# First attention with tiles of 128 keys: thinned context copied together, loads in another order

## The chip, the cores and the metric

One core of a Trainium2 chip runs the whole program. The metric is the device time of one execution in microseconds. The kernel before takes 984.52 us, the median of three runs (982.49 to 987.75).

## What is computed

The program is a small decoder with five blocks behind each other: a first cross attention, causal self-attention, a mixture of experts, an alignment by dynamic time warping, a latent attention and a last mixture. The change lies in the first one. 128 query rows `x` attend to 12,544 context rows of width 256, with 16 heads of width 16, and head h sees only every s-th context row, s in turn 1, 2, 4, 8:

```python
Q = decoder_input @ Wq.T + bq
K = encoder_output @ Wk.T + bk
V = encoder_output @ Wv.T + bv
...
for h in range(NUM_HEADS):
    s = STRIDE_LIST[h]
    K_h = K[:, h, ::s, :]
    V_h = V[:, h, ::s, :]
    scores = jnp.einsum('btd,bsd->bts', Q[:, h], K_h) * scale
    attn = jax.nn.softmax(scores, axis=-1)
    head_outs.append(jnp.einsum('bts,bsd->btd', attn, V_h))
```

The context's squared row norms, which the alignment needs much later, are made beside it.

## The kernel before

Heads of one stride form a group g (0 to 3, stride 2^g), so group g has 12,544 / 2^g keys. The context arrives transposed (`ctxT`, features on the partitions) in 14 chunks of `LCH` = 896 rows, in two buffers by turns.

*First pass.* Each chunk makes four parts (`PARTS`, line 38): two of group 0 with 448 keys each, one of group 1 with 448 keys taken at stride 2, and one that holds group 2 (224 keys, stride 4) and group 3 (112 keys, stride 8) side by side. A part n goes through five steps:

- `project(n)` on PE: the keys and values of its four heads, in PSUM bank n % 3. The moving operand is the chunk itself, read with the group's stride (L1022).
- `take_part(n)` on ACT: keys with their bias to SBUF (L548), values with theirs (L554), and behind it up to two rows of norms (`square_rows`, L560).
- `top(n)` on PE: scores of all queries against the keys, four heads in banks 4 to 7 (L1036). It waits until DVE has taken the tops of part n - 1.
- `take_tops(n)` on DVE: the largest score per query and head over the part's columns (L735).
- `turn_values(n)` on PE: values turned in tiles of `KT` = 112 keys into bank 3 (L1046), which `store_values(n)` on DVE copies to `vals` (L745).

PE runs `project(n)`, `top(n - 2)`, `turn_values(n - 2)` in this order; DVE `take_tops(n)`, `store_values(n)`. A matmul of fp32 shows as two instructions in the trace, so a projection of two halves of the features counts x4.

*Score pass.* With the row maxima known, the scores are made anew, transposed, in tiles of 112 keys and quads of four tiles (`QUADS`, 53 of them). `score(m)` on PE writes two pairs of banks (L1074), ACT makes exp of each pair (L577, 1024 elements a partition), `attend(m)` on PE multiplies them with the stored values (L1083). Three pairs of banks go round, so `score(m + 1)` waits for the first exp of quad m.

*The start and SP's queue.* SP issues `x`, three constants, the weights `xw_kv`, `xw_q`, `xw_o`, the bias `b_o`, two context chunks and the first norm rows (lines 312 to 333). GpSimd puts the weights into the layout of the groups when all four of `xw_in` are there (L494, L499); PE then makes the queries (L1010). ACT issues the small biases `b_kv` and `b_q` (twelve DMAs) before the square root of the layer norm (L531). Later, SP loads chunk q when the parts of chunk q - 2 are projected, and seven norm rows when ACT has squared the seven before. After the scores of group 0, SP loads the weights of the second block into the space of its keys.

Of the kernel before, what the change touches and what calls it, by code (L numbers as in the profile page):

```python
# [11 lines left out]
ALU = mybir.AluOpType  # L12
# [3 lines left out]
P = 128  # L16
# [9 lines left out]
KT = 112  # L26
LCH = 8 * KT
# [5 lines left out]
TILES = [k // KT for k in KEYS]  # L33
TILE_AT = [sum(TILES[:g]) for g in range(XG + 1)]
HALF = LCH // 2
PARTS = [[(0, 0, HALF, 0)], [(0, HALF, HALF, 0)], [(1, 0, HALF, 0)], [(2, 0, LCH >> 2, 0), (3, 0, LCH >> 3, LCH >> 2)]]
NPART = 4 * NLCH
TOPS = [2 * NLCH, NLCH, NLCH, NLCH]
TOP_AT = [sum(TOPS[:g]) for g in range(XG + 1)]
NF = NCTX // P // NLCH  # L40
QUADS = [(g, t, min(4, TILES[g] - t)) for g in range(XG) for t in range(0, TILES[g], 4)]
FIRST_QUADS = TILES[0] // 4
# [46 lines left out]
def build_program(nc, a):  # L89

    ctx = ExitStack()
    with ctx:
# [31 lines left out]
        vals = region(KEY_AT[XG], TILE_AT[XG] * VW, parts=KT)  # L124
        at = KEY_AT[XG] + TILE_AT[XG] * VW
        values = [region(at + n * HALF, HALF) for n in range(3)]
        ctxT = [region(at + 3 * HALF + n * DC * LCH, DC, LCH) for n in range(2)]
        probs = [region(at + n * 1024, 2, 4 * P, parts=KT) for n in range(5)]
        assert at + 3 * HALF + 2 * DC * LCH <= ARENA and at + 5 * 1024 <= ARENA
# [142 lines left out]
        def signal(*names):  # L272
            for n in names:
                S[n] = sem(n)

        signal("const_in", "x_in", "xw_in")
# [4 lines left out]
               "norm_rows_in", "norms_ready", "norm_parts_ready", "q_ready", "q_blocks",  # L281
# [29 lines left out]
        def _(sp):  # L311
            sp.dma_start(x[0][:, :], a["x"]).then_inc(S["x_in"], 16)
            sp.dma_start(ident[:, :], a["ident"]).then_inc(S["const_in"], 16)
            sp.dma_start(causal[:, :], a["causal"]).then_inc(S["const_in"], 16)
            sp.dma_start(shift[:, :], a["shift"]).then_inc(S["const_in"], 16)
            for t, n in ((w_kv_in, "xw_kv"), (w_q_in, "xw_q"), (w_o, "xw_o")):
                sp.dma_start(t if n != "xw_o" else t[:, :, :], a[n].rearrange("(c p) n -> p c n", p=P)).then_inc(S["xw_in"], 16)
            sp.dma_start(b_o[:, :], a["xb_o"].broadcast_to((P, D))).then_inc(S["xw_in"], 16)
# [4 lines left out]
            def load_norm_rows(n):  # L323
                if n >= 1:

                    sp.wait_ge(S["norms_ready"], NF * n)
                sp.dma_start(norm_rows[:, :, :], rows_src[:, n * NF:(n + 1) * NF, :]).then_inc(S["norm_rows_in"], 16)
# [7 lines left out]
            load_ctxT(0)  # L335
            load_ctxT(1)
            load_norm_rows(0)
# [149 lines left out]
        def _(pool):  # L487
# [3 lines left out]
            pool.wait_ge(S["xw_in"], 16 * 4)  # L491
# [9 lines left out]
            nc.gpsimd.memset(vals.rearrange("p (n w) -> p n w", w=XD + 1)[:, :, XD:XD + 1], 1.0).then_inc(S["vals_ones"], 1)  # L501

# [25 lines left out]
        def _(act):  # L528
# [7 lines left out]
            act.wait_ge(S["b_q_clear"], 1)  # L536
            for h in range(XH):
                act.dma_start(b_q[HR * h:HR * h + XD, :], a["xb_q"][XD * h:XD * (h + 1), :]).then_inc(S["xb_in"], 16)
            ln_std(0)
            act.wait_ge(S["keep_ready"], 4)  # L540

            def take_part(n):
                q, u = divmod(n, 4)

                act.wait_ge(S["proj_ready"], n + 1)
                for g, lo, num, col in PARTS[u]:
                    to = KEY_AT[g] + q * (LCH >> g) + lo
                    last = nc.scalar.activation(keys[:, to:to + num], bank[:, n % 3, col:col + num], ACT.Identity, scale=keep[:, 4:5], bias=b_keys[:, g:g + 1])  # L548
                last.then_inc(S["keys_ready"], 1)
                if n >= 3:  # L550

                    act.wait_ge(S["values_turned"], n - 2)
                for g, lo, num, col in PARTS[u]:
                    last = nc.scalar.activation(values[n % 3][:, col:col + num], bank[:, n % 3, col:col + num], ACT.Identity, bias=b_kv[:, g:g + 1])  # L554
                last.then_inc(S["values_ready"], 1)

            def square_rows(q, lo, hi):
                for f in range(q * NF + lo, q * NF + hi):
                    act.wait_ge(S["norm_rows_in"], 16 * (q + 1))
                    nc.scalar.activation(norm_rows[:, f % NF, :], norm_rows[:, f % NF, :], ACT.Square, accum_out=norms[:, 0, f:f + 1]).then_inc(S["norms_ready"], 1)  # L560
# [6 lines left out]
            square_rows(NLCH - 1, 4, 6)  # L567
            square_rows(NLCH - 1, 6, NF)

            for k in range(2 * len(QUADS)):  # L570
                g, t, num = QUADS[k // 2]
# [5 lines left out]
                nc.scalar.activation(probs[k % 5][:, :, 0:num * P], bank[0:KT, pair_at:pair_at + 2, 0:num * P], ACT.Exp, scale=XD ** -0.5).then_inc(S["probs_ready"], 1)  # L577
# [112 lines left out]
        def _(dve):  # L690
# [39 lines left out]
            def take_tops(n):  # L730
                q, u = divmod(n, 4)
                dve.wait_ge(S["tops_ready"], n + 1)
                for g, lo, num, col in PARTS[u]:
                    slot = TOP_AT[g] + (2 * q + u if g == 0 else q)
                    last = nc.vector.tensor_reduce(maxes[:, :, slot:slot + 1], bank[:, 4:8, col:col + num], AX.X, ALU.max)  # L735
                last.then_inc(S["tops_taken"], 1)

            def store_values(n):
                q, u = divmod(n, 4)
                dve.wait_ge(S["values_turned"], n + 1)  # L740
                for g, lo, num, col in PARTS[u]:
                    tiles = num // KT
                    first = TILE_AT[g] + (q * (LCH >> g) + lo) // KT
                    slot = col // KT
                    last = nc.vector.tensor_copy(vals[:, first * VW:(first + tiles) * VW].rearrange("p (n w) -> p n w", w=XD + 1)[:, :, 0:XD],  # L745
                                                 bank[0:KT, 3, slot * P:(slot + tiles) * P].rearrange("p (n w) -> p n w", w=HR)[:, :, XD:HR])
                last.then_inc(S["vals_stored"], 1)
# [249 lines left out]
        def _(pe):  # L997
# [16 lines left out]
            def project(n):  # L1014
                q, u = divmod(n, 4)
                if u == 0:
# [3 lines left out]
                for g, lo, num, col in PARTS[u]:  # L1020
                    for c in range(DC):
                        last = nc.tensor.matmul(bank[:, n % 3, col:col + num], w_kv[:, c, g * P:(g + 1) * P],  # L1022
# [344 lines left out]
```

## Time and profile before

| | |
|---|---|
| median of three runs | 984.52 us |
| the profiled execution | 980.01 us, of which its span is 978.2 |
| first pass over the context | first `top` 20.88 us, last 204.54 |
| score pass | first score 210.56 us, last values about 338.8 |
| the other four blocks and the alignment | from about 344 us to the end |
| busy share of the span | PE 70%, DVE 50%, ACT 35%, POOL 4% |

The profile is that of one execution. Its windows view gives the busy time of each engine in a stretch and the granted clock of PE (1.00 is full speed); the chain of waits follows the end back to what released each step; the groups give the mean duration of like instructions; the timeline shows single instructions with what they waited for in brackets.

### The profile page before, as it was taken

How to read it: one execution, taken by the hardware profiler on the slowest of the kernel's cores; microseconds unless marked ns; L12 is line 12 of the kernel's file. 1: busy time of each engine (PE TensorE's matmuls, PEld its weight loads, DVE VectorE, ACT ScalarE, POOL GpSimd, SP SyncE). 2: the span in 40 equal slices, each digit the busy share in tenths (PEclk: the TensorE clock that was granted, in tenths of full speed). 3: DMA queues.
4: the chain of work that ended last, by engine and by line, in shares of the span. 5: the costliest groups of instructions: out<-in, count | busy, mean ns of one | idle time of the engine just before them, and what ended most of it. 6: DMA issues, size and time to landing. Idle time of an engine off the chain costs nothing.

```text
span 978.2 us, 14715 instructions
## 1 busy us (share of the span) xinstructions
PE 686.3 (70%) x5770; PEld 437.0 (45%) x5770; DVE 492.3 (50%) x885; ACT 345.9 (35%) x696; POOL 37.9 (4%) x22
## 2 busy tenths in 40 slices
PE   5999999979989878796969953333324566600877
PEld 3454554447767637463436532222222343400464
DVE  2666666640000053624026788888889971122414
ACT  2665665648878714211531200000003432200321
POOL 1000000000000000004000000000007000000000
PEclk9999999979999985997985555555555679855755
DMA  5434434200060080800995453333927978710100
GB/s 174 136 129 151 151 122 143 101 14 3 4 247 6 4 308 6 317 7 8 304 318 156 142 139 93 95 97 94 275 68 241 333 247 264 246 37 11 46 0 6
DMA packets 86367, 128.22 MB, mean 131 GB/s; under 512 B 7898, under 2 KB 70302, under 8 KB 86233
## 3 DMA queue, kind: packets, MB, share of 16 engines
q1 hardware_dynamic: 66714, 112.48, 36.7%
q10 hardware_dynamic: 19488, 14.53, 4.9%
q8 instruction: 46, 0.75, 0.3%
q0 software_dynamic: 96, 0.26, 0.1%
q14 instruction: 23, 0.19, 0.1%
HBM read 98.11 MB, written 29.14 MB: 130 GB/s over the span
## 4 chain that ended last, share of the span: by engine, by line
PE 42%; DVE 29%; ACT 8%; DVEq 7%; DMA 6%; issue 5%; SPq 1%; POOL 0%; POOLq 0%; ACTq 0%
DVE arena L903 9%; PE bank L1074 7%; PE bank L1022 6%; DVE maxes L735 6%; PE bank L1222 6%; PE bank L1036 6%; ACT arena L577 5%; DVEq L946 5%; DVE arena L907 5%; PE bank L1186 2%; PE bank L1236 2%; DMA arena<-in_ctx 2%; DVEq L948 2%; DVE arena L948 2%; PE bank L1202 2%
## 5 line engine op out<-in xcount | busy, mean ns | idle before, releaser
L903 DVE TENSOR_TENSOR_SCAN arena<-arena,bank 64x197 f32<-64x197 f32 x191 | 119.3, 625 | 76.8 <-PE bank L1236 42.8
L1236 PE MATMUL bank<-arena,shift 128*64 128x1 f32 x380 | 70.5, 255 | 105.8 <-DVE arena L903 105.6
L735 DVE TENSOR_REDUCE maxes<-bank 128x4 f32<-128x1792 f32 (+2 forms) x70 | 107.8, 1557 | 64.4 <-PE bank L1036 64.4
L577 ACT ACTIVATE arena<-bank 112x1024 f32<-112x1024 f32 (+1 forms) x106 | 101.7, 1012 | 33.5 <-PE bank L1074 33.5
L1236 PEld LDWEIGHTS bank<-arena,shift 128*64 128x64 f32 x380 | 54.3, 203 | 132.6 <-DVE arena L903 128.1
L1253 PE MATMUL bank<-arena,tri 128*128 128x256 f32 x196 | 74.3, 530 | 53.3 <-DMA arena<-in_ctx 43.6
L1022 PE MATMUL bank<-arena,w_kv 128*128 128x448 f32 (+1 forms) x280 | 106.6, 518 | 0.0
L1222 PE MATMUL bank<-arena,w_kv 128*128 128x196 f32 (+1 forms) x176 | 80.5, 570 | 13.1 <-DMA query_blocks<-norms_d 8.9
L1253 PEld LDWEIGHTS bank<-arena,tri 128*128 128x128 f32 x196 | 47.4, 261 | 79.9 <-DMA arena<-in_ctx 57.2
L644 ACT ACTIVATE arena<-arena,choice_consts 128x1568 f32<-128x1568 f32 x8 | 13.5, 1693 | 171.5 <-DVE arena L925 170.6
L1074 PE MATMUL bank<-query_blocks,arena 32*112 32x128 f32 x1680 | 62.8, 285 | 12.8 <-issue 3.5
L907 DVE TENSOR_TENSOR arena<-arena 64x196 f32<-64x196 f32 x190 | 67.7, 356 | 6.5
L771 DVE RECIPROCAL small<-bank 128x16 f32<-128x16 f32 x1 | 0.3, 256 | 128.3 <-PE bank L1099 128.3
L1074 PEld LDWEIGHTS bank<-query_blocks,arena 32*112 32x112 f32 x1680 | 51.3, 176 | 28.4 <-ACT arena L577 21.3
L1022 PEld LDWEIGHTS bank<-arena,w_kv 128*128 128x128 f32 x280 | 50.4, 196 | 27.4 <-issue 27.4
L548 ACT ACTIVATE arena<-bank,b_keys,keep 128x448 f32<-128x448 f32 (+2 forms) x70 | 42.6, 629 | 56.1 <-PE bank L1022 55.6
L1036 PE MATMUL bank<-arena,query_blocks 32*128 32x448 f32 (+2 forms) x560 | 56.2, 488 | 7.2 <-DVE maxes L735 5.3
L948 DVE CAST arena<-arena 128x1 f32 x127 | 19.5, 154 | 77.5 <-issue 77.5
L1083 PE MATMUL bank<-arena 112*17 112x128 f32 x1680 | 56.8, 276 | 0.2 <-ACT arena L577 0.2
L664 ACT ACTIVATE arena<-bank 128x512 f32<-128x512 f32 x49 | 28.9, 594 | 63.1 <-PE bank L1253 63.1
L1222 PEld LDWEIGHTS bank<-arena,w_kv 128*128 128x128 f32 x176 | 37.4, 253 | 24.0 <-DMA query_blocks<-norms_d 9.9
L560 ACT ACTIVATE norm_rows<-norm_rows 128x256 f32<-128x256 f32 x98 | 40.0, 415 | 22.9 <-DMA norm_rows<-in_ctx 22.9
(190 smaller groups left out, 786.5 us busy)
## 6 DMA issues: line engine op xcount, KB each, us to landing
arena<-in_ctxT SPq DMA_DIRECT2D x14, 896.0 KB, 4.7
norm_rows<-in_ctx SPq DMA_DIRECT2D x14, 896.0 KB, 4.4
arena<-in_ctxT SPq DMA_DIRECT2D x32, 392.0 KB
arena<-in_ctx SPq DMA_DIRECT2D x49, 256.0 KB, 3.9
prefix_d<-arena SPq DMA_DIRECT2D x49, 256.0 KB, 3.0
cost_d<-arena SPq DMA_DIRECT2D x27, 344.8 KB, 3.5
arena<-cost_d ACTq DMA_DIRECT2D x10, 788.0 KB, 7.6
dist_d<-arena ACTq DMA_DIRECT2D x32, 197.0 KB, 5.1
```

The source lines that it names most:

```text
L577: nc.scalar.activation(probs[k % 5][:, :, 0:num * P], bank[0:KT, pair_at:pair_at + 2, 0:num * P], ACT.Exp, scale=XD ** -0.5).then_inc(S["p ...
L735: last = nc.vector.tensor_reduce(maxes[:, :, slot:slot + 1], bank[:, 4:8, col:col + num], AX.X, ALU.max)
L903: nc.vector.tensor_tensor_scan(cost_ring[0:TL, at:at + TW], pair[0:TL, :], dist_ring[n][0:TL, s % TU * TW:(s % TU + 1) * TW], bank[0:TL, 4 ...
L907: nc.vector.tensor_tensor(pair[0:TL, 1:TW], cost_ring[0:TL, at + 1:at + TW], cost_ring[0:TL, at:at + TB], ALU.min).then_inc(S["pair_ready" ...
L948: nc.vector.tensor_copy(marks[:, j:j + 1], picks_of[:, bass.ds(mark, 1)]).then_inc(S["marks_ready"], 1)
L1022: last = nc.tensor.matmul(bank[:, n % 3, col:col + num], w_kv[:, c, g * P:(g + 1) * P], ctxT[q % 2][:, c, lo:lo + (num - 1) * (1 << g) + 1 ...
L1036: last = nc.tensor.matmul(bank[:, 4 + h, col:col + num], queries[rows_h, g, :], keys[rows_h, of:of + num], start=True, stop=True)
L1074: last = nc.tensor.matmul(bank[0:KT, at_bank, j * P:(j + 1) * P], keys[rows_h, of:of + KT], lowered[rows_h, g, :], start=True, stop=True)
L1083: last = nc.tensor.matmul(bank[HR * h:HR * h + XD + 1, 6, g * P:(g + 1) * P], vals[:, at_v + h * (XD + 1):at_v + (h + 1) * (XD + 1)], prob ...
L1222: nc.tensor.matmul(bank[:, n % 4, lo:hi], xm2T[:, c, :], ctxT_ring[n % 4][:, c, lo:hi], start=(c == 0), stop=False)
L1236: nc.tensor.matmul(bank[0:TL, 4 + s % 2, 0:1], shift[:, 0:TL], cost_ring[:, at:at + 1], start=True, stop=True).then_inc(S["hopped"], 1)
L1253: last = nc.tensor.matmul(bank[:, 2 + i % 2, b * D:(b + 1) * D], tri[:, :], ctx_ring[i % PR][:, b, :], start=True, stop=True)
```

## The change

- The context of groups 2 and 3 is thinned first: GpSimd copies every fourth column of a chunk into `thin[2]`, every eighth into `thin[3]`, close together. Two chunks fill a part of 448 keys of group 2, four chunks one of group 3 (the last has 224). PE projects from there without a stride.
- A chunk's 896 keys of group 0 are cut into 512 + 384. `PARTS` is now one list of 53 parts.
- `KT` is 128: 185 tiles in 47 quads. Where a part begins or ends inside a tile, the tile's pieces are turned and stored apart. Quads run on over the borders of groups.
- Norm rows are loaded as four and three rows with a semaphore each; ACT squares them evenly over the parts.
- SP issues `xw_kv` and `xw_q` right behind `x`; GpSimd waits for these two alone. `xw_o` and `b_o` come behind the second chunk with a semaphore of their own, on which the output projection waits. `b_q` is issued by SP between the two chunks, and ACT makes its square root behind the first four biases.

```diff
-KT = 112
-LCH = 8 * KT
+KT = P
+LCH = 896
...
+def part_list():
+
+    parts = []
+    for q in range(NLCH):
+        parts += [(0, q, 0, 512, q * LCH), (0, q, 512, LCH - 512, q * LCH + 512), (1, q, 0, LOT, q * LOT)]
+        if q % 2 == 1:
+            parts.append((2, q, 0, LOT, q // 2 * LOT))
+        if q % 4 == 3 or q == NLCH - 1:
+            parts.append((3, q, 0, (q % 4 + 1) * (LCH >> 3), q // 4 * LOT))
+    return parts
...
-QUADS = [(g, t, min(4, TILES[g] - t)) for g in range(XG) for t in range(0, TILES[g], 4)]
-FIRST_QUADS = TILES[0] // 4
+TILE_LIST = [(g, t, min(KT, KEYS[g] - t * KT)) for g in range(XG) for t in range(TILES[g])]
+QUADS = [TILE_LIST[n:n + 4] for n in range(0, len(TILE_LIST), 4)]
+FIRST_QUADS = -(-TILES[0] // 4)
+NA = 4
...
             sp.dma_start(x[0][:, :], a["x"]).then_inc(S["x_in"], 16)
+            for t, n in ((w_kv_in, "xw_kv"), (w_q_in, "xw_q")):
+                sp.dma_start(t, a[n].rearrange("(c p) n -> p c n", p=P)).then_inc(S["xw_in"], 16)
...
             def load_ctxT(q):
                 if q >= 2:
-                    sp.wait_ge(S["proj_ready"], 4 * (q - 1))
+                    sp.wait_ge(S["proj_ready"], parts_before(q - 2, (0, 1)))
+                    sp.wait_ge(S["thinned"], 2 * (q - 1))
...
             for q in range(2, NLCH):
+                load_norm_rows(q - 1, 0)
                 load_ctxT(q)
-                load_norm_rows(q - 1)
-            load_norm_rows(NLCH - 1)
+                load_norm_rows(q - 1, 1)
...
-            pool.wait_ge(S["xw_in"], 16 * 4)
+            pool.wait_ge(S["xw_in"], 16 * 2)
...
+            for q in range(NLCH):
+                pool.wait_ge(S[f"ctxT_in{q % 2}"], 16 * (q // 2 + 1))
+                for g, of in ((2, q % 2), (3, q % 4)):
+                    if of == 0 and q:
+                        pool.wait_ge(S["proj_ready"], parts_before(q - 1, (g,)))
+                    w = LCH >> g
+                    nc.gpsimd.tensor_copy(thin[g][:, :, of * w:(of + 1) * w], ctxT[q % 2][:, :, 0:LCH:1 << g]).then_inc(S["thinned"], 1)
...
             for n in range(NPART):
                 take_part(n)
-                if n >= 2:
-                    q, u = divmod(n - 2, 4)
-                    square_rows(q, 2 * u, min(2 * u + 2, NF))
+                square_rows(FR * max(0, n - 1) // NPART, FR * n // NPART)
...
+                if g >= 2:
+                    pe.wait_ge(S["thinned"], 2 * (q + 1))
...
+                for c in range(DC):
+                    of = thin[g][:, c, 0:num] if g >= 2 else ctxT[q % 2][:, c, lo:lo + (num - 1) * (1 << g) + 1:1 << g]
+                    last = nc.tensor.matmul(bank[:, n % 3, 0:num], w_kv[:, c, g * P:(g + 1) * P], of, start=(c == 0), stop=(c == DC - 1))
...
+                for slot, (t, p, c, k) in enumerate(slices(n)):
+                    if p:
+                        last = nc.tensor.matmul(bank[p:p + k, 3, slot * P:(slot + 1) * P], values[n % 3][:, c:c + k], ident[:, :], start=True, stop=True)
+                    else:
+                        last = nc.tensor.transpose(bank[0:k, 3, slot * P:(slot + 1) * P], values[n % 3][:, c:c + k], ident[:, :])
```

On PE, the order of the first pass before, from the first chunk on (L1022 `project`, L1036 `top`, L1046 `turn_values`):

```order
L1036 MATMUL bank<-arena,query_blocks 128x448 x4
L1046 MATMUL bank<-ident,arena 112x128 x4
L1022 MATMUL bank<-arena,w_kv 128x224 x2
L1022 MATMUL bank<-arena,w_kv 128x112 x2
L1036 MATMUL bank<-arena,query_blocks 128x448 x4
L1046 MATMUL bank<-ident,arena 112x128 x4
L1022 MATMUL bank<-arena,w_kv 128x448 x2
```

And now, in the second chunk (L1072 `project`, L1083 `top`, L1092 and L1094 `turn_values`):

```order
L1083 MATMUL bank<-arena,query_blocks 128x512 x4
L1094 MATMUL bank<-ident,arena 128x128 x4
L1072 MATMUL bank<-arena,w_kv 128x448 x2
L1083 MATMUL bank<-arena,query_blocks 128x384 x4
L1094 MATMUL bank<-ident,arena 128x128 x3
L1072 MATMUL bank<-arena,w_kv 128x512 x2
L1083 MATMUL bank<-arena,query_blocks 128x448 x4
L1092 MATMUL bank<-ident,arena 64x128
L1094 MATMUL bank<-ident,arena 128x128 x3
```

The projections of 224 and 112 columns are gone; widths of 512, 384 and 448 follow each other, and a `top` of 384 can have a projection of 512 behind it. L1092 is the half tile at a seam.

On SP, the start before:

```order
L312 DMA rows_even<-in_x 128x256
L313 DMA ident<-in_ident 128x128
L314 DMA causal<-in_causal 128x128
L315 DMA shift<-in_shift 128x128
L317 DMA arena<-in_xw_kv 128x2x512
L317 DMA arena<-in_xw_q 128x2x256
L317 DMA w_o<-in_xw_o 128x2x256
L318 DMA b_o<-in_xb_o 128x256
L333 DMA arena<-in_ctxT 128x2x896 x2
L327 DMA norm_rows<-in_ctx 128x1792
```

And now:

```order
L351 DMA rows_even<-in_x 128x256
L353 DMA arena<-in_xw_kv 128x2x512
L353 DMA arena<-in_xw_q 128x2x256
L354 DMA ident<-in_ident 128x128
L355 DMA causal<-in_causal 128x128
L356 DMA shift<-in_shift 128x128
L373 DMA arena<-in_ctxT 128x2x896
L378 DMA b_q<-in_xb_q 16x4 x4
L373 DMA arena<-in_ctxT 128x2x896
L380 DMA w_o<-in_xw_o 128x2x256
L381 DMA b_o<-in_xb_o 128x256
L366 DMA norm_rows<-in_ctx 128x1024
```

The weights of keys and queries moved ahead of the constants, the first chunk two places up, `w_o` and `b_o` behind both chunks, and `b_q` came over from ACT's queue.

## Rows read from the trace of the kernel before

**Rows 1.** Windows view: length, busy (x) of PE, PEld, DVE, ACT, POOL, PEclk, DMA, GB/s.

```profile
31.30:44.62 13.32, 13.03 (x75) 6.68 (x76) 9.01 (x11) 8.07 (x25) 0.00 (x0) 1.00 0.41 140
...
204.00:210.00 6.00, 3.46 (x23) 2.48 (x23) 3.87 (x12) 0.00 (x0) 0.00 (x0) 0.50 0.01 3
...
222.00:245.00 23.00, 21.41 (x640) 17.29 (x640) 0.00 (x0) 19.50 (x22) 0.00 (x0) 1.00 0.02 4
```

**Rows 2.** Chain of waits, first pass: start us, length us, engine and line.

```profile
16.30 4.58 PE bank L1022 x12
...
34.21 0.96 PE bank L1036 x8
...
35.76 2.40 PE bank L1022 x8
...
39.19 2.04 DVE maxes L735
41.36 1.07 PE bank L1036 x8
42.45 2.04 DVE maxes L735
...
204.54 1.56 PE bank L1036 x16
```

**Rows 3.** Groups by line and shape, DVE in the first pass.

```profile
L735 DVE TENSOR_REDUCE maxes<-bank 128x4 f32<-128x1792 f32 x42 | 85.1, 2026 | 53.3 <-PE bank L1036 53.3
...
L745 DVE COPY arena<-bank 112x256 f32<-112x256 f32 x42 | 17.4, 414 | 0.0
L735 DVE TENSOR_REDUCE maxes<-bank 128x4 f32<-128x896 f32 x14 | 15.3, 1093 | 11.1 <-PE bank L1036 11.1
...
L745 DVE COPY arena<-bank 112x64 f32<-112x64 f32 x14 | 3.0, 213 | 0.0
```

**Rows 4.** Timeline of PE, two projections of 448 columns: start us, length us.

```profile
42.81 1.67 PE L1022 MATMUL bank<-arena,w_kv 128*128 128x448 f32 x4
...
45.80 1.74 PE L1022 MATMUL bank<-arena,w_kv 128*128 128x448 f32 x4
```

**Rows 5.** Timeline of the start, all engines: start us, length us.

```profile
3.08 0.47 SPq L317 DMA_DIRECT2D arena<-in_xw_q  x1
...
8.20 1.28 ACT L531 ACT_TABLE_LOAD   x1 [8.20 <-issue]
...
10.92 0.61 POOL L494 COPY w_q<-arena 128x512 f32<-128x512 f32 x1 [9.20 <-DMA b_o<-in_xb_o]
11.28 0.42 DVE L708 COPY ln_outT<-bank 128x256 f32<-128x256 f32 x1 [0.84 <-PE bank L1001]
11.48 1.16 POOL L499 COPY w_kv<-arena 128x512 f32<-128x512 f32 x2
...
12.70 3.60 PE L1010 MATMUL bank<-ln_outT,w_q 128*128 128x128 f32 x16 [1.45 <-POOL w_kv L499]
...
13.96 0.22 DVE L719 TENSOR_REDUCE keep<-ident 128x4 f32<-128x64 f32 x1 [2.26 <-DMA b_q<-in_xb_q]
```

**Rows 6.** DMA issues of the first 230 us: size, median us from issue to landing.

```profile
arena<-in_ctxT SPq DMA_DIRECT2D x14, 896.0 KB, 4.7
...
arena<-in_xw_q SPq DMA_DIRECT2D x1, 256.0 KB, 4.1
...
b_q<-in_xb_q ACTq DMA_DIRECT2D x4, 0.2 KB, 6.7
```

**Rows 7.** DMA issues between 4.5 and 5.0 us.

```profile
arena<-in_ctxT SPq DMA_DIRECT2D x1, 896.0 KB, 8.5
```

**Rows 8.** Timeline of the score pass, one quad: start us, length us.

```profile
219.85 1.14 PE L1074 MATMUL bank<-query_blocks,arena 32*112 32x128 f32 x32
...
220.92 1.07 PE L1083 MATMUL bank<-arena 112*17 112x128 f32 x32
221.06 1.94 ACT L577 ACTIVATE arena<-bank 112x1024 f32<-112x1024 f32 x2 [0.35 <-PE bank L1074]
```

More of the change, by code:

```diff
@@ L123, in build_program @@
         keys = region(0, KEY_AT[XG])
-        vals = region(KEY_AT[XG], TILE_AT[XG] * VW, parts=KT)
+        vals = region(KEY_AT[XG], TILE_AT[XG] * VW)
         at = KEY_AT[XG] + TILE_AT[XG] * VW
[L126 to L129, printed above, removed]
+        values = [region(at + n * 512, 512) for n in range(3)]
+        ctxT = [region(at + 3 * 512 + n * DC * LCH, DC, LCH) for n in range(2)]
+        thin = [None, None] + [region(at + 3 * 512 + 2 * DC * LCH + n * DC * LOT, DC, LOT) for n in range(2)]
+        probs = [region(at + n * 1024, 2, 4 * P) for n in range(5)]
+        assert at + 3 * 512 + 2 * DC * LCH + 2 * DC * LOT <= ARENA and at + 5 * 1024 <= ARENA
         w_kv_in = region(KEY_AT[XG], DC, XG * P)
@@ L535, in _ @@
                     act.dma_start(b_kv[HR * h + XD * k:HR * h + XD * (k + 1), :], a["xb_kv"][XW * k + XD * h:XW * k + XD * (h + 1), :]).then_inc(S["xb_in"], 16)
[L536 to L539, printed above, removed]
+                if h == 1:
+                    ln_std(0)
             act.wait_ge(S["keep_ready"], 4)
             def take_part(n):
-                q, u = divmod(n, 4)
+                g, q, lo, num, first = PARTS[n]
@@ L545, in take_part @@
+                to = KEY_AT[g] + first
                 act.wait_ge(S["proj_ready"], n + 1)
[L546 to L549, printed above, removed]
+                nc.scalar.activation(keys[:, to:to + num], bank[:, n % 3, 0:num], ACT.Identity, scale=keep[:, 4:5], bias=b_keys[:, g:g + 1]).then_inc(S["keys_ready"], 1)
@@ L550, in take_part @@
                 if n >= 3:
                     act.wait_ge(S["values_turned"], n - 2)
[L553 to L560, printed above, removed]
+                nc.scalar.activation(values[n % 3][:, 0:num], bank[:, n % 3, 0:num], ACT.Identity, bias=b_kv[:, g:g + 1]).then_inc(S["values_ready"], 1)
@@ L1031, in top @@
                     pe.wait_ge(S["tops_taken"], n)
-                for g, lo, num, col in PARTS[u]:
-                    of = KEY_AT[g] + q * (LCH >> g) + lo
-                    for h in range(XH):
-                        rows_h = slice(HR * h, HR * (h + 1))
-                        last = nc.tensor.matmul(bank[:, 4 + h, col:col + num], queries[rows_h, g, :], keys[rows_h, of:of + num], start=True, stop=True)
+                for h in range(XH):
+                    rows_h = slice(HR * h, HR * (h + 1))
+                    last = nc.tensor.matmul(bank[:, 4 + h, 0:num], queries[rows_h, g, :], keys[rows_h, of:of + num], start=True, stop=True)
                 last.then_inc(S["tops_ready"], 1)
             def turn_values(n):
-                u = n % 4
                 pe.wait_ge(S["values_ready"], n + 1)
@@ L1043, in turn_values @@
                     pe.wait_ge(S["vals_stored"], n)
-                tiles = sum(num for g, lo, num, col in PARTS[u]) // KT
-                for t in range(tiles):
-                    last = nc.tensor.transpose(bank[0:KT, 3, t * P:(t + 1) * P], values[n % 3][:, t * KT:(t + 1) * KT], ident[:, :])
+                for slot, (t, p, c, k) in enumerate(slices(n)):
[3 more added lines that the diff above has]
+                        last = nc.tensor.transpose(bank[0:k, 3, slot * P:(slot + 1) * P], values[n % 3][:, c:c + k], ident[:, :])
                 last.then_inc(S["values_turned"], 1)
@@ L1106, in _ @@
             for c in range(DC):
+                if c == 0:
+                    pe.wait_ge(S["xo_in"], 32)
                 last = nc.tensor.matmul(bank[:, 4, 0:D], xoT[:, c, :], w_o[:, c, :], start=(c == 0), stop=(c == DC - 1))
```

114 lines of the change are left out of this document (65 added, 49 removed).

## The prediction

> **What bounds the kernel now.** The windows view comes first, for the shape of each stretch. In the first pass over the context one chunk takes 13.32 us, PE is busy for 13.03 of them, DVE for 9.01, ACT for 8.07, at the full granted clock [rows 1]. A busy PE need not be the bound, so the chain of waits is read next. It goes round two rings in turn [rows 2]. One is DVE's: the reduction at 39.19 lasts 2.04, the next `top` follows at 41.36, and the next reduction starts at 42.45. That is 3.26 us from reduction to reduction, because the four score banks exist once: `top` may not write while DVE reads. The other ring is PE's own: after the `top` at 34.21 (0.96) and the turning of the values (0.59, to 35.76) comes a projection of 2.40 us, and only at 38.16 the next `top`, 3.95 later. That projection is the fourth part of a chunk, strides 4 and 8 with 224 + 112 columns. An ordinary one of 448 columns takes 1.67, at stride 2 1.74 [rows 4]. So 336 widely strided columns cost 1.4 times what 448 close ones do. The 55 steps from the first `top` (20.88) to the last (204.54) take 183.7 us [rows 2].
>
> In the score pass a cycle per quad of four key tiles is ACT's 1.94 busy and 0.35 idle, 2.29 us [rows 8]: exp of one pair of banks, then the score matmuls that had waited for the pair, then exp again. It takes 53 cycles.
>
> In the start PE's queries begin at 12.70, behind three GpSimd copies that began at 10.92, when the broadcast of `b_o` had landed [rows 5]. The weights they copy were issued at 3.08 and landed 4.1 later, at 7.2 [rows 5, 6].
>
> **The change, part by part.**
>
> *Parts and thinning.* The thinned context is copied close together by GpSimd, and two chunks' stride-4 columns (four chunks' stride-8 columns) make one projection of 448. The 56 parts become 53: 14 of 512 keys, 14 of 384, 24 of 448, and a last one of 224. Keys are the same (23,520), and a 512 and a 384 balance to two of 448: reduction and `top` both grow with columns ((2026 - 1093) ns for 896 elements, 1.04 ns each [rows 3]; 64 columns more are 256 elements, 0.27, and 0.96 x 64/448 = 0.14 of `top`: the ring is 0.4 longer). So DVE's ring gives 52 steps x 3.26 = 169.5 us. PE's ring for 448 is 0.96 + 0.59 (the chain's pieces) + 1.67 to 1.74 = 3.22 to 3.29, level with DVE's. PE is later in two places of the order: a projection of 512 (1.67 x 512/448 = 1.91) behind a `top` of 384 (0.82 + 0.44 + 1.91 = 3.17 against 3.26 - 0.4 = 2.86) and behind one of 448 (3.46 against 3.26), three times each. That adds (0.31 + 0.20) x 3 = 1.5. 171.0 against 183.7: **-12.7 us**. Ends: PE late by 0.2 at every step (52 x 3.46 = 179.9, -3.8), and no excess at all (-14.2).
>
> The last part has 224 columns where the old one had 336: 448 elements less to reduce at 1.04 ns are 0.47, one reduction and four `top` matmuls fall away, a store more comes in. From the last `top` to the first score I take **-0.8**; between 0 and 1.2 it matters little.
>
> *What hides the rest.* The value turned at a tile's seam costs one more copy of 64 elements (0.21 [rows 3]) in 24 parts. It runs after the reduction while PE writes the next `top` (42.45 - 41.23 = 1.22 of DVE time [rows 2], of which 0.21 for the seam and, between the rows of 64 and 256 elements, 0.35 for three whole tiles are used [rows 3]), so nothing. Without that cover it would be 24 x 0.21 = 5. GpSimd's copies are 448 and 224 elements a partition per chunk. The row of 512 elements took 0.61 [rows 5], so 0.53 + 0.27 = 0.80 of a chunk's 12.2 us on an engine that did nothing there. The trace of before has no GpSimd copy with a step of 16 or 32 bytes; if such reads slow it as they slowed PE, double, and 1.6 is still hidden. The Trainium skill (GPSIMD Engine Reference, Performance pitfalls for Q7 kernels) speaks against such copies: a read with a step over 8 bytes costs about 2.9 cycles an element instead of 1.9. By that the copies are, as an estimate, half as long again, and the sum stays.
>
> *Waits on the queue.* A context load now also waits for GpSimd, and stands on SP behind a half load of norm rows that waits for ACT's squares. Behind that wait are the load for chunk q and so PE's projection. The wait for four of a chunk's seven squares ends about three parts into chunk q-2; the projection is some 3.9 parts x 3.26 = 12.7 us later, and a load lands in 4.7 [rows 6], plus half a norm load of like speed. Some 5 us stay free. ACT, at 8.07 of 13.32, carries the same activations in fewer pieces. The norm rows in halves end ACT waits that nobody waited for: nothing. The doubled number of norm issues lies on a queue that waits most of the time: nothing.
>
> *The start.* The weights' issue moves up three places of about 0.47, so 7.2 becomes 5.8. The copies start there instead of at 10.92: 5.1 earlier, and at 7.2 even in the old place (3.7, the lower end). PE also needs the normalised rows. Their square root, with its table load of 1.28, waited until 8.20 behind twelve DMA issues on ACT [rows 5]; behind four, a third of that, it is done by about 5 and off the path. Queries then run from 7.6 to 11.2. The first chunk's load took 8.5 from its issue [rows 7]; it is issued two places or about 1 us earlier, at 3.6, with 384 KB less in front, so it lands by 12.1 and may cost up to 0.9. Three projections of 4.58 [rows 2] give `top` at about 15.8 instead of 20.88. Against that stand the last bias pieces: now issued on ACT behind the square root, the last at about 7.7, and if they take b_q's 6.7 to land [rows 6] they come at 14.4; DVE could begin on them at 13.96 before. Its eight small steps behind them, at the first one's 0.22 [rows 5], make 16.2. **-4.7**, ends -2.5 (weights as in the old place, chunk late too) and -5.1.
>
> *Score pass.* 210 tiles of 112 become 185 of 128, 53 quads become 47, and 6 x 2.29 = **-13.7**, if a quad's cycle stays. ACT works on 128 lanes instead of 112 with the same 1024 elements. On PE the columns that move stay 128; the loaded ones go from 112 to 128. The row nearest to this is the value matmul: it loads 17 columns and takes 1.07 for 32, where the score matmul with 112 takes 1.14 as shown, 1.07 to the next start [rows 8]. Loaded columns hardly count, so I keep 2.29. The other end is a cycle that grows by 128/112, 2.62 x 47 = 123 us, hence no gain.
>
> **Sum.** 12.7 + 0.8 + 4.7 + 13.7 = 31.9. The profiled execution took 980.0, so 948.1. The median of the runs shown is 984.5, 4.5 above it, and a new median should stand likewise: 952.6, say **953**. What a measurement can tell from no change is 0.5%, 4.9 us.
>
> **Rivals.**
> 1. *A wider tile costs its width.* The score cycle grows with the keys per tile, the 13.7 go, and 966 remains. For it: the score matmul's load is on the chain. Against: the 17-column row. 11%.
> 2. *GpSimd holds DVE up.* If each copy stands before a reduction, 14 x 0.8 to 1.6 = 11 to 22 us come back: 964 to 975. The one overlap in the trace speaks against it: DVE's copy at 11.28 took 0.42 with a GpSimd copy beside it from end to end, where the same 256 elements take 0.41 alone [rows 3, 5]. The Trainium skill (SBUF — State Buffer, Who interferes with whom) has a shared port pair that either engine locks for a whole instruction, but lets a `tensor_reduce` on trn2 and an instruction with at most one SBUF input outside the two-port modes go free. By its lock alone this rival would hold; by its exceptions it does not, and the overlap agrees. 6%.
> 3. *PE's clock falls in the first pass: slower than before.* From 204 to 210 PE was busy for 3.46 of 6.00 and the granted clock was 0.50, which is the 1.2 GHz level; at 21.41 of 23.00 it was 1.00 [rows 1]. The new first pass leaves PE gaps of some 0.3 us behind a wide `top` (3.66 - 1.10 - 0.59 - 1.67), where before it had nearly none. A part at the low level costs PE 2 x (0.96 + 0.59 + 1.70) = 6.5, which is 3.2 more. The gain of 31.9 is used up when 10 of the 53 parts run so, and the kernel is over 0.5% slower from 12 on; all of them would give some 1,120 (953 + 52 x 3.2). Against it: the score pass had 0.93 of its time busy, with a gap in every cycle, and ran at 1.00. 3%.
> 4. *The start gives nothing*, because biases or the first chunk come as late as before: 957. 9%.
>
> **How the numbers follow.** Forecast 71%, the rivals as said. The rivals 1 to 3 hold 20%; part of 1 and 2 (a cycle that grows by half as much, copies that meet DVE now and then) lies below 964. Downwards the far ends of the start and the first pass give 0.4 + 1.5, PE turning faster than its chain pieces a little more, and the runs shown scatter by 2 below their median and 3 above. So the range is 944 to 964. Faster by over 0.5% in all cases but the third and a mishap that I have not seen: 0.95. Same 0.02, slower 0.03.
>
> **What would show it.** The first `top` should start at about 16 us and the last at about 187; the strided projections of 2.40 should be gone; the reductions should start 3.26 apart, 3.6 behind wide and 2.9 behind narrow ones; the first 1024-element exp to the last should be six cycles of 2.29 shorter. It is wrong if exp's cycle is above 2.3, if DVE's reductions of 1792 elements take more than 2.03 while GpSimd copies, if PE waits for a context load, or if the granted clock falls below 1.00 before the last parts.

## The result and the profile after

The changed kernel takes 952.0 us, the median of four runs (946.84 to 957.7), against 983.8 for the kernel before beside it (982.49 to 987.75): ratio 0.970, 95% interval 0.962 to 0.978. Here and below a ratio is taken over runs in the chip's faster state alone, so it can differ from that of the medians, which are of all runs. The forecast was 953.0. The profiled execution took 946.84 us, its span is 945.0; before it was 980.0 and 978.2.

The page of the kernel after, part 1. Instructions fell from 14,715 to 13,505; POOL's busy time rose from 37.9 to 59.3 us:

```profile
span 945.0 us, 13505 instructions
...
PE 658.5 (70%) x5165; PEld 406.9 (43%) x5165; DVE 492.8 (52%) x877; ACT 325.4 (34%) x650; POOL 59.3 (6%) x50
```

The windows view (columns as in [rows 1]). The first row is four steps of the first pass, as many as a chunk had before; the second lies between the passes; the last two are the whole first block and everything behind it:

```profile
44.94:58.00 13.06, 12.40 (x65) 5.52 (x65) 9.35 (x10) 8.34 (x26) 1.58 (x2) 1.00 0.41 142
189.00:195.00 6.00, 4.08 (x36) 2.34 (x32) 4.34 (x15) 0.00 (x0) 0.00 (x0) 0.50 0.00 0
0.00:314.89 314.89, 281.02 (x3837) 165.01 (x3837) 135.79 (x169) 199.02 (x401) 25.89 (x38) 0.98 0.31 107
314.89:945.00 630.11, 377.53 (x1328) 241.90 (x1328) 356.97 (x708) 126.41 (x249) 33.42 (x12) 0.65 0.49 150
```

PE now has gaps in the first pass (12.40 of 13.06), but its granted clock there is 1.00 as before; the one stretch at 0.50 is where it was. The chain of waits (start us, length us, engine and line) shows where each part ends. L1049 turns the normalised rows, L1058 makes the queries, L1072 projects, L1083 is `top`, L1092 and L1094 turn values, L781 reduces, L1121 scores, L625 is exp, and L749 is the first step of the second block:

```profile
3.15 3.72 DMA shift<-in_shift
...
6.92 0.70 PE bank L1049 x2
...
8.22 3.75 PE bank L1058 x16
11.97 5.39 PE bank L1072 x12
17.36 1.11 PE bank L1083 x8
...
51.31 2.30 DVE maxes L781
...
53.75 0.93 PE bank L1083 x8
...
55.15 1.50 PE bank L1072 x4
56.66 1.02 PE bank L1083 x8
57.67 0.36 PE bank L1092 x2
58.04 0.48 PE bank L1094 x3
58.52 1.72 PE bank L1072 x4
60.23 0.96 PE bank L1083 x8
...
80.13 0.93 PE bank L1083 x8
...
83.25 0.96 PE bank L1083 x8
...
188.47 1.13 PE bank L1083 x8
...
193.87 2.13 PE bank L1121 x32
...
202.35 1.03 ACT arena L625
...
203.43 1.22 PE bank L1121 x32
...
204.67 1.03 ACT arena L625
...
314.89 0.44 DVE ln_stats L749
```

These rows answer to [rows 2, 8]. The last points of before are these in its chain (L1074 scores, L701 is the first step of the second block):

```profile
210.56 2.11 PE bank L1074 x32
...
331.65 1.19 PE bank L1074 x32
...
344.17 0.44 DVE ln_stats L701
```

From both chains, the first block by parts:

| us | before | after | difference | predicted |
|---|---|---|---|---|
| start, to the first `top` | 20.88 | 17.36 | -3.5 | -4.7 |
| first pass, first to last `top` | 183.66 | 171.11 | -12.6 | -12.7 |
| between the passes, to the first score | 6.02 | 5.40 | -0.6 | -0.8 |
| score pass, to the second block | 133.61 | 121.02 | -12.6 | -13.7 |
| end of the first block | 344.17 | 314.89 | -29.3 | -31.9 |
| everything behind it | 634.0 | 630.1 | -3.9 | 0 |

The code of the last row is the same in both. In three traces of the changed kernel it took 630.1, 635.8 and 638.6 us, while the first block ended at 314.9, 315.6 and 314.2. So, as far as three traces go, the scatter between runs of one kernel is made behind the first block, and the 3.9 is a piece of it. What the change gave is about 29 us.

The groups by line and shape in the first pass (L557 is GpSimd's thinning; its 14 + 14 are all there are), which answer to [rows 3]:

```profile
L781 DVE TENSOR_REDUCE maxes<-bank 128x4 f32<-128x1792 f32 x24 | 48.6, 2026 | 21.0 <-PE bank L1083 21.0
...
L557 POOL COPY arena<-arena 128x448 f32<-128x448 f32 x14 | 14.0, 997 | 128.1 <-DMA arena<-in_ctxT 64.6 <-PE bank L1072 63.5
L557 POOL COPY arena<-arena 128x224 f32<-128x224 f32 x14 | 8.3, 592 | 6.0 <-PE bank L1072 6.0
```

The reduction of 1792 elements takes 2026 ns, to the nanosecond what it took [rows 3], with an engine beside it that did not run before.

### The profile page after: what moved, and what is told of

Same layout as the page of the kernel before. It is cut to its first block, busy times and chain, and to the rows that moved or that the text cites. A ratio compares the mean times of both kernels' runs of the same rounds, so it can differ in the third digit from the quotient of the medians.

```text
span 945.0 us, 13505 instructions
## 1 busy us (share of the span) xinstructions
PE 658.5 (70%) x5165; PEld 406.9 (43%) x5165; DVE 492.8 (52%) x877; ACT 325.4 (34%) x650; POOL 59.3 (6%) x50
## 4 chain that ended last, share of the span: by engine, by line
PE 43%; DVE 29%; ACT 8%; DMA 7%; DVEq 7%; issue 6%; SPq 1%; POOL 0%; POOLq 0%; ACTq 0%
DVE arena L951 9%; PE bank L1270 6%; PE bank L1121 6%; PE bank L1083 6%; DVE maxes L781 5%; PE bank L1072 5%; ACT arena L625 5%; DVEq L994 5%; DVE arena L955 4%; PE bank L1234 2%; PE bank L1284 2%; DMA arena<-in_ctx 2%; DMA query_blocks<-norms_d 2%; DVEq L996 2%; PE bank L1094 2%
## 5 line engine op out<-in xcount | busy, mean ns | idle before, releaser
L781 DVE TENSOR_REDUCE maxes<-bank 128x4 f32<-128x1792 f32 (+3 forms) x53 | 106.5, 2009 | 50.3 <-PE bank L1083 50.3
L625 ACT ACTIVATE arena<-bank 128x1024 f32<-128x1024 f32 (+1 forms) x94 | 89.7, 1008 | 33.8 <-PE bank L1121 33.8
L1072 PE MATMUL bank<-arena,w_kv 128*128 128x448 f32 (+3 forms) x212 | 89.2, 545 | 0.0
L1121 PE MATMUL bank<-query_blocks,arena 32*128 32x128 f32 (+1 forms) x1480 | 57.9, 290 | 10.8 <-issue 2.5
L601 ACT ACTIVATE arena<-bank,b_keys,keep 128x448 f32<-128x448 f32 (+3 forms) x53 | 38.2, 721 | 74.9 <-PE bank L1072 74.9
L1083 PE MATMUL bank<-arena,query_blocks 32*128 32x448 f32 (+3 forms) x424 | 54.9, 584 | 10.7 <-DVE maxes L781 9.3
L1121 PEld LDWEIGHTS bank<-query_blocks,arena 32*128 32x128 f32 (+1 forms) x1480 | 47.9, 191 | 24.9 <-ACT arena L625 18.6
L1129 PE MATMUL bank<-arena 128*17 128x128 f32 (+1 forms) x1480 | 50.4, 277 | 0.5 <-ACT arena L625 0.5
L1270 PEld LDWEIGHTS bank<-arena,w_kv 128*128 128x128 f32 x176 | 38.0, 258 | 21.5 <-DMA query_blocks<-norms_d 7.6
L1072 PEld LDWEIGHTS bank<-arena,w_kv 128*128 128x128 f32 x212 | 36.6, 192 | 21.2 <-issue 17.2
L681 ACT ACTIVATE arena<-bank,x_norm 128x392 f32<-128x392 f32 x32 | 18.8, 588 | 74.1 <-PE bank L1273 74.1
```

What stands on the lines that cost most here:

```text
L625: nc.scalar.activation(probs[k % 5][:, :, 0:num * P], bank[:, pair_at:pair_at + 2, 0:num * P], ACT.Exp, scale=XD ** -0.5).then_inc(S["prob ...
L781: nc.vector.tensor_reduce(maxes[:, :, SLOT[n]:SLOT[n] + 1], bank[:, 4:8, 0:num], AX.X, ALU.max).then_inc(S["tops_taken"], 1)
L1072: last = nc.tensor.matmul(bank[:, n % 3, 0:num], w_kv[:, c, g * P:(g + 1) * P], of, start=(c == 0), stop=(c == DC - 1))
L1083: last = nc.tensor.matmul(bank[:, 4 + h, 0:num], queries[rows_h, g, :], keys[rows_h, of:of + num], start=True, stop=True)
L1121: last = nc.tensor.matmul(bank[0:num, at_bank, j * P:(j + 1) * P], keys[rows_h, of:of + num], lowered[rows_h, g, :], start=True, stop=True)
L1129: last = nc.tensor.matmul(bank[HR * h:HR * h + XD + 1, 6, g * P:(g + 1) * P], vals[0:num, at_v + h * (XD + 1):at_v + (h + 1) * (XD + 1)], ...
```

## The experiments

The main theory: three terms on the path (start, strided projections, number of quads), each by itself, and copies and norm halves that cost and give nothing. Each of the first runs undoes or doubles one of these. Block ends below are to be read against 314.9, 315.6 and 314.2.

**The changed kernel again**, with no edit, to see what part of a difference is one chip's.

> The changed kernel again, beside the kernel before on one chip. In its trace the score pass began 16.7 us earlier than before (start 3.5, first pass 12.6, tail 0.6) and the first block ended 29.3 earlier. If that is all of the gain, the ratio on one chip is about 0.970 (29 of 984), and the runs of one chip lie within 2 us of each other, so that the 947 and the 957 of the first runs are two chips. If part of the gain comes from later blocks, the ratio is nearer 0.966 and the blocks behind the first differ by some 4 us in the trace.

953.0 (946.35 to 958.29) against 980.15 (976.39 to 980.4): 0.973, 0.967 to 0.979. One chip gave both the low and the high time, so they are not two chips. By the three traces above they come from behind the first block. A second repeat, of six runs:

> The changed kernel once more, in five rounds beside the kernel before. The first block ended 28.6 to 29.3 us earlier in two traces, and what follows it took 629 to 639 us in ten traces of unlike kernels with 634 before, so the gain should be that of the first block: ratio about 0.970, and the scatter of single runs some 10 us, made behind the first block. If the medians' 32 of the first timing is the true gain, the ratio is 0.967 or less.

954.25 (947.2 to 956.49) against 980.71: 0.973, 0.969 to 0.978. The three intervals overlap; the ratios of the two repeats put the gain at 26 to 27, the end of the first block in the three traces at 28.5 to 30.

**Start undone.** The order of loads of before, with the biases on ACT's queue and the square root behind all of them, in the changed kernel:

```diff
-            for t, n in ((w_kv_in, "xw_kv"), (w_q_in, "xw_q")):
-                sp.dma_start(t, a[n].rearrange("(c p) n -> p c n", p=P)).then_inc(S["xw_in"], 16)
             sp.dma_start(ident[:, :], a["ident"]).then_inc(S["const_in"], 16)
...
+            for t, n in ((w_kv_in, "xw_kv"), (w_q_in, "xw_q"), (w_o, "xw_o")):
...
+            sp.dma_start(b_o[:, :], a["xb_o"].broadcast_to((P, D))).then_inc(S["xw_in"], 16)
...
-            pool.wait_ge(S["xw_in"], 16 * 2)
+            pool.wait_ge(S["xw_in"], 16 * 4)
...
-                if h == 1:
-                    ln_std(0)
...
+            ln_std(0)
```

> The changed kernel with the queue order, the biases and the square root of the start as before. Theory: the start is a term of its own on the path, first top at about 20.9 instead of 17.4 us, all later marks equally later, 3.5 us slower than the changed kernel. Rival: the first pass makes up for a late start because its loads wait for nothing, 0 to 1 us slower.

955.4 (952.5 to 962.62): 0.978, 0.974 to 0.983. That is 2.4 above the first repeat on the same chip, less than the scatter; the trace tells more. Its chain, with line numbers two lower than after's for PE (L1056 queries, L1070 projections, L1081 `top`), waits for `b_o` again:

```profile
4.11 6.86 DMA b_o<-in_xb_o
...
12.80 3.78 PE bank L1056 x16
16.58 5.67 PE bank L1070 x12
22.25 1.11 PE bank L1081 x8
```

The first `top` is at 22.25 and the block ends at 319.9, 4.3 to 5.7 later than in the three traces of after. The start is a term of its own and nothing behind it takes it back: the first pass takes 171.2 here too. The first `top` of after varies, 17.36, 16.83 and 15.89 in three traces. Six more traces of this study leave the start alone and have it between 15.83 and 16.84; the middle of the nine is 16.5. Before has one trace with 20.88, so the term is 3.5 to 5.0, and 4.4 by the middle. The trace of after that was shown has the latest of the nine.

**Wide step on PE again.** The parts keep their 448 columns, but groups 2 and 3 read the context chunk at step 4 and not the thinned copy, and the load of a chunk waits for these parts too. Their values and keys are then made of other elements of the context.

```diff
-sp.wait_ge(S["proj_ready"], parts_before(q - 2, (0, 1)))
+sp.wait_ge(S["proj_ready"], parts_before(q - 2, (0, 1, 2, 3)))
...
-of = thin[g][:, c, 0:num] if g >= 2 else ...
+of = ctxT[q % 2].rearrange("p c n -> p (c n)")[:, 0:4 * num - 3:4] if g >= 2 else ...
```

> The changed kernel, but the eleven projections of groups 2 and 3 read every fourth element of the chunk itself instead of the thinned copy (other context rows than the reference's, the same number of columns; GpSimd still copies). Theory: the wide step is what made these projections slow; at 0.40 us for 224 columns one of 448 takes about 3.2 instead of 1.6 us, PE's ring 4.75 instead of 3.26, 11 times 1.5: 15 to 17 us slower than the changed kernel, the first pass 187 instead of 171 us. Rival: narrow instructions were slow, not the step; then 448 columns take 1.6 to 1.7 also so, and nothing is lost.

966.6 (963.75 to 969.78): 0.988, 0.984 to 0.992. Its chain around two such parts:

```profile
48.66 1.57 PE bank L1072 x4
...
52.03 3.14 PE bank L1072 x4
55.17 0.86 PE bank L1083 x8
...
56.51 3.15 PE bank L1072 x4
```

448 columns at step 4 take 3.15. The piece at 48.66 is a part of group 1, 448 columns at step 2, with 1.57; 448 close ones, a thinned part in the chain of after, take 1.50 (at 55.15). So step 4 doubles the time, and step 2 adds 0.07. The last `top` moves from 188.5 to 200.5, and the block ends at 326.7, 11 to 12.5 later. So the step was the price of the old projection of 2.40 [rows 2], not the narrowness of its pieces: its 336 columns at 3.15 for 448 make 2.36. Ten parts of 448 and the last of 224 at 1.65 more would be 17.3 us; the first pass grew by 13.0 (184.1 against 171.1), a little less than expected. No context load stands in its chain, so the growth is not a wait for the later loads; that the rest lies beside DVE's reductions is likely, not shown.

**Thinning twice.** Every GpSimd copy runs two times:

```diff
-                    nc.gpsimd.tensor_copy(thin[g]...).then_inc(S["thinned"], 1)
+                    nc.gpsimd.tensor_copy(thin[g]...).then_inc(S["copied_once"], 1)
+                    pool.wait_ge(S["copied_once"], 2 * q + g - 1)
+                    nc.gpsimd.tensor_copy(thin[g]...).then_inc(S["thinned"], 1)
```

> The changed kernel with every thinning copy made twice by GpSimd, the same result. Theory: GpSimd's copies (measured 1.00 and 0.59 us, 1.6 a chunk of 12.2) stand beside everything, so 3.2 a chunk changes nothing: first pass 171 us, DVE's reduction of 1792 elements 2.03 us on average, first block's end within 1 us of the changed kernel's 315. Rival: the copies hold DVE up; 14 times 1.6 makes the first pass up to 22 us longer, and some reductions or stores show more than their usual time.

954.7 (two runs): 0.975, 0.966 to 0.983. Groups by shape in its first pass:

```profile
L783 DVE TENSOR_REDUCE maxes<-bank 128x4 f32<-128x1792 f32 x24 | 48.6, 2026 | 21.1 <-PE bank L1085 21.1
...
L557 POOL COPY arena<-arena 128x448 f32<-128x448 f32 x14 | 14.0, 1000 | 108.4 <-PE bank L1074 55.7 <-DMA arena<-in_ctxT 52.8
L559 POOL COPY arena<-arena 128x448 f32<-128x448 f32 x14 | 13.8, 989 | 0.9
```

Twice the copies leave the reduction at 2026 ns; the first pass takes 171.2 us, as ever, and the block ends at 314.2. The copies cost nothing, and DVE is not held up by them.

**Tiles of 112 keys**, with two parts of 448 for group 0, other places in SBUF, and everything else as after:

```diff
-KT = P
+KT = 112
...
-        parts += [(0, q, 0, 512, q * LCH), (0, q, 512, LCH - 512, q * LCH + 512), ...]
+        parts += [(0, q, 0, LOT, q * LCH), (0, q, LOT, LOT, q * LCH + LOT), ...]
```

> The changed kernel with tiles of 112 keys: 53 quads, all parts of 448 keys and no seams, thinned copies and start as changed. Theory: the score pass's gain is six cycles less of 2.32, so it is lost: 53 cycles of 2.29 give back 13.7 less the 1.4 that the wider tile costs, 12.3; the first pass without seams and without parts of 512 is 1 to 2 us shorter. In all 10 to 11.5 us slower than the changed kernel. Rival: the cycle per quad depends on the keys in it, then 112 keys cost 0.29 us less each cycle and nothing is lost.

965.0 (957.24 to 968.34): 0.985, 0.979 to 0.991. Two points of its chain:

```profile
192.27 2.10 PE bank L1123 x32
...
326.42 0.44 DVE ln_stats L751
```

The score pass takes 134.1, against 121.0 (and 122.3 and 122.4 in the two other traces of after) and 133.6 before. The number of quads is the term. The first pass takes 170.5, 0.6 less than with 512 + 384. Its granted clock fell before the end (0.50 from 183.4 on; in after from 187.6), and the step from the `top` at 183.28 to the one at 187.39 took 4.11, 0.85 more than in after. So uneven parts and seams cost between 0.6 and 1.4.

**Norm rows whole**, seven at a time as before:

```diff
             def load_norm_rows(n, half):
-                lo, hi = (0, NA) if half == 0 else (NA, NF)
+                if half == 0:
+                    return
+                lo, hi = 0, NF
```

> The changed kernel with each chunk's seven norm rows in one load behind the context load, as before the change. Theory: the halves are worth nothing, ACT gets back waits on norm rows of 2 to 4 us a chunk, which the two parts of lead that the projections have hide; first pass 171 to 172 us. Rival: ACT in the changed kernel has less slack a chunk than before (a chunk is 12.2 instead of 13.3 us), the keys come late, and the first pass is 5 us longer or more.

947.7 (two runs): 0.967, 0.959 to 0.976. The groups of ACT in its first pass:

```profile
L613 ACT ACTIVATE norm_rows<-norm_rows 128x256 f32<-128x256 f32 x97 | 39.5, 413 | 41.9 <-DMA norm_rows<-in_ctx 41.9
```

ACT waits 41.9 us for norm rows, where it waited 22.9 before the change and not at all after it, and the first pass takes 171.1 in spite of that. A wait can be removed in full and be worth nothing.

**Warm start.** `ident` goes ahead of the weights with a semaphore of its own, so that PE turns the normalised rows earlier, and twelve idle matmuls keep PE busy between its steps until the first projection:

```diff
+            sp.dma_start(ident[:, :], a["ident"]).then_inc(S["ident_in"], 16)
             for t, n in ((w_kv_in, "xw_kv"), (w_q_in, "xw_q")):
...
-            pe.wait_ge(S["const_in"], 48)
+            pe.wait_ge(S["ident_in"], 16)
+            warm(2)
             turn_ln(0)
+            warm(6)
...
+            warm(4)
```

> The changed kernel with the identity loaded behind x, the turn of the normalised rows waiting for it alone, and twelve small matmuls on PE that keep it busy between the start's steps. Theory: of the start's shortfall against the forecast (3.5 instead of 4.7) about 0.6 is the wait for the last constant and 0.8 is PE at 1.2 GHz in the first projections; queries at the high level take 1.9 instead of 3.75 and the projections 4.6 instead of 5.4, then the context's landing at 10.9 is the limit: first top at about 15.6 instead of 17.0, 1 to 2 us faster, which the timing cannot tell from the changed kernel. Rival: PE does not reach the high level earlier, and the small matmuls only add to the path, 0 to 2 us slower.

943.01 to 953.75 in three runs, and 2978.79 in a fourth that nothing here explains: 0.965, 0.956 to 0.973. Its timeline (L1064 queries, L1054 the idle matmuls, L1080 projections):

```profile
5.41 2.77 PE L1054 MATMUL bank<-ident 128*128 128x128 f32 x12
...
10.90 1.06 PE L1054 MATMUL bank<-ident 128*128 128x128 f32 x8
...
11.42 1.52 POOL L557 COPY arena<-arena 128x448 f32<-128x448 f32 x2 [2.03 <-DMA arena<-in_ctxT]
...
11.80 4.75 PE L1080 MATMUL bank<-arena,w_kv 128*128 128x512 f32 x12
```

The normalised rows are turned at 4.93 and by the chain the queries are made by 11.07, earlier than in any trace of after (11.30 to 11.97). The first projections take 4.58 on the chain, as in the fastest trace of after. Then the first chunk is what is missing; it lands at 11.42, and the idle matmuls run on to 11.80. The first `top` is at 16.55, inside what after shows without the edit (15.89 to 17.36), and the block ends at 314.1. Against the middle of 16.5 nothing is gained: behind the constants stands the context itself.

**Reductions halved**, to ask whether PE's ring and DVE's are level as the prediction had them. The maximum is taken over the first half of each part's columns alone. It is subtracted in the exponent, so it cancels out of the softmax; what is lost is the guard against overflow for the other keys.

```diff
-nc.vector.tensor_reduce(maxes[...], bank[:, 4:8, 0:num], AX.X, ALU.max)
+nc.vector.tensor_reduce(maxes[...], bank[:, 4:8, 0:num // 2], AX.X, ALU.max)
```

> The changed kernel with DVE taking the tops of only the first half of a part's columns (the row maxima are those of half the keys), PE's work unchanged. Theory: DVE's and PE's rings are level, so taking about 1 us from DVE's ring leaves PE's: parts of 448 in 3.1 to 3.2 instead of 3.26, of 512 in 3.3 to 3.4 instead of 3.64, of 384 in 2.7 instead of 2.9; first pass 4 to 9 us shorter. Rival: DVE's ring alone is the bound; 53 parts shorten by 0.9 to 1.0 us each, first pass some 45 us shorter.

936.8 (two runs): 0.956, 0.946 to 0.966. Its chain in the fourth chunk has no DVE in it at all:

```profile
50.37 0.86 PE bank L1083 x8
51.23 0.47 PE bank L1094 x3
51.70 1.51 PE bank L1072 x4
53.21 0.96 PE bank L1083 x8
54.17 0.36 PE bank L1092 x2
54.54 0.48 PE bank L1094 x3
55.02 1.72 PE bank L1072 x4
56.73 0.96 PE bank L1083 x8
```

The first pass takes 158.8 instead of 171.1, 12.3 less where 4 to 9 less was expected. So the rings were not level: DVE's was the longer one by 12 us. PE alone needs 2.84 from the `top` at 50.37 to the one at 53.21, and 3.52 from there to 56.73; over the 52 steps its mean is 3.05. The same kernel once more, six runs:

> The kernel with the tops of half the columns (the shift under exp is the maximum over half the keys of each part), timed. In its trace the first pass was 12.2 us shorter than in the changed kernel and the first block ended at 301.7 instead of 315; the time should be 13 us below the changed kernel's on the same chip, ratio about 0.957. If the later blocks give it back, it lies within 5 us of the changed kernel.

935.2 (932.26 to 937.16): 0.956, 0.952 to 0.960. Beside after on the same chip that is 19 us less; the first block ends at 300.8, 13.4 sooner. Where the other 5.6 come from is not settled: they lie behind the first block, where the other trace of this kernel took 638.7 us and this one 631.9. It is the fastest version of this study. To use it one must know that a key outside the halves never exceeds the maximum by so much that exp overflows; with other inputs that isn't given.

## Why the prediction was right, and where not

**Sum.** 31.9 was forecast and 29.3 came in the first block. (The medians lie 31.8 apart, but the ratio of 0.970 makes 29.) The forecast of 953.0 stood on the profiled execution plus 4.5, as the runs shown before stood above it. That the median came out only 1 us below it is luck in part: the steps fell short by 2.6, and runs of the same code scatter by over 10 us.

**First pass: right for the most part.** 171.0 was forecast, 171.1 came. The strided projections are gone, the steps are 3.26 behind equal parts, and PE stands in the chain in the two places of the order that the prediction named. From the `top` at 56.66 to the one at 60.23 it is 3.57 (forecast 3.46, for a projection of 512 behind a `top` of 448), from 80.13 to 83.25 it is 3.12 (forecast 3.17, behind a `top` of 384). The 3.46 was near by two errors that cancel: the projection of 512 took 1.72 and not 1.91, and the seam, which the prediction costed on DVE alone, has a price on PE too, 0.36 + 0.48 for a turning that was put at 0.59. What was wrong is "level with DVE's". The prediction took the `top` and the turning from the chain, 0.96 + 0.59, but the projection from the timeline, 1.67 to 1.74, and timeline pieces overlap (in [rows 8], 219.85 + 1.14 ends behind 220.92). The projection that [rows 4] have at 45.80 with 1.74 is this on the chain of before:

```profile
45.96 1.58 PE bank L1022 x4
```

A close one takes 1.50. So PE's ring for a part of 448 is 3.05 to 3.13, not 3.22 to 3.29, against DVE's 3.26; and the strided 2.40 was 1.6 times a close part of 448, not 1.4. With DVE out of the way the 52 steps are 12 us shorter, 0.24 each, and their mean is 3.05. The forecast took no harm from it, because it was made from the longer ring, DVE's.

**Score pass: right in kind, 1.1 too high.** Six quads went, but the cycle is 204.67 - 202.35 = 2.32 and not 2.29, since the score matmul took 1.22 on the chain where the chain of before has 1.19. 47 x 0.03 = 1.4 covers it. By the prediction's own sign, a cycle above 2.3, this term was wrong, by 0.02. In the two repeats the score pass gained 11.3 and 11.2: the granted clock there is 0.50 for some 3 us inside it (from 269.0 to 271.5, and from 260.5 to 263.5), where the trace of after has 1.00 from 202 to its end. The sentence that "loaded columns hardly count" holds within 0.03 a quad; the first rival, with 2.62, is excluded by both this row and the run with tiles of 112.

**Start: near in size, wrong in its path.** 4.7 was forecast; 3.5 came in the trace of after, 4.4 in the middle of nine traces. The queries start at 8.22, not 7.6: the weights landed 4.5 after their issue at 1.66, not 4.1, and the three constants, which the change put behind 768 KB of weights, land 3.7 after theirs where it was 2.0 before. PE turns the normalised rows only at 6.92, when `shift` is there. The prediction followed every load that moved up and overlooked those that were moved past. Of the 0.6 it explains the smaller part: in the warm start, where the rows are turned early, the queries start at 7.97.

The projections then took 5.39 in this trace, 5.03 and 4.58 in two others of the kernel. The windows view prints a granted clock of 1.00 for all of these stretches, but the clock record of the three traces begins only at 13.47, 12.58 and 10.99 us, and the view prints 1.00 where it has none. The matmuls tell more: in these projections the longest takes 1061 ns in the trace of after and 595 in the second repeat, and in the warm start six idle matmuls (x12) take 2.77 at 5.41 and four (x8) 1.06 at 10.90. So PE was still at the lower of its two levels in the first of the projections of after, and reached the upper one at another time in each run. That is 0.81 of the 1.58 by which the first `top`, at 17.36, came behind the 15.8 of the prediction's path on PE; the queries were 0.62 late and took 0.15 longer.

On the other side the biases, taken as last at 14.4, were there at 11.87 and the first chunk at 10.95, both off the path; so the fourth rival, the start that gives nothing, failed on both legs, and the 16.2 of the forecast, which the biases had set, is near the middle of the nine traces for another reason than the one given.

**Costed at nothing, and so it was.** Norm halves, the doubled number of issues and the copies, each by the run or row above. The seams, costed at nothing, and the uneven parts, costed at 1.5, took 0.6 to 1.4 together. The copies were mis-sized: 0.997 + 0.592 = 1.59 a chunk, where 0.80 was taken and 1.6 was the bound. By the Trainium skill (GPSIMD Engine Reference, Performance pitfalls for Q7 kernels) they should have been half as long again than close ones, an estimate of 1.2; the trace says about twice, so here the bound from PE's row was the better guide. The second rival needed that these copies hold DVE up; twice as many did not lengthen one reduction. The third needed the granted clock to fall in the first pass; it stayed at 1.00 up to 187.4, one step before the last `top`, with PE idle for 0.66 of 13.06.

## What to carry to other kernels

Where two engines pass work round in a ring, "level" has to be tried, not summed from rows of two views: take the work of one engine out of the ring and see by how much the other one is shorter. A load that moves up moves others down; of every queue that is reordered, price the transfers that end up behind it, and ask which one is late next (here weights, then constants, then the context). Compare a start over several traces before explaining one of them: here the one shown was the latest of nine. And read the gain from the stretch that was changed, when the rest of the program scatters by a third of it.

## What was not expected of the hardware

A projection that reads fp32 from SBUF at step 4 takes twice the time: 448 columns 3.15 us on the chain, against 1.50 close together and 1.57 at step 2. The Trainium skill (SBUF — State Buffer, in the note on cachelines) has a stride of 4 fp32 as the reach that is still free; for this read the trace says that it is not. GpSimd pays nearly as much, 997 ns for 448 elements at step 4 and 592 for 224 at step 8, where 512 close ones took 0.61 us [rows 5].

The granted clock has no record in the first 10 to 19 us of these traces, so the 1.00 that the windows view prints there is no measurement. What tells the level is the length of like matmuls, 1061 against 595 ns above.
